# Last key pieces in tiles of their own, and cross queries split around the last key block

### What is the reference?

```python
mixed = jnp.where(vm, x @ v_qkv, x @ l_qkv)
q, k, v = jnp.split(mixed, 3, axis=-1)
q, k, v = (heads(q, NH, HD), heads(k, NH, HD), heads(v, NH, HD))
q, k = apply_rotary(q, k, position_ids, l)
ctx = sdpa(q, k, v, causal=True)
ctx = ctx.transpose(0, 2, 1, 3).reshape(b, l, H)
hidden_states = residual + jnp.where(vm, ctx @ v_dense, ctx @ l_dense)
ci = rms_norm(hidden_states, ln_post_cross_w)
cq = heads(ci @ cq_w, NH, CHD)
ckv = encoder_outputs @ ckv_w
ck, cv = jnp.split(ckv, 2, axis=-1)
...
cctx = sdpa(cq, ck, cv, causal=False)
```

### Which lines change?

In `queries_values_keys` the four key pieces of the last sequence are made in the four tiles of `sq` and rounded into four tiles of `w_hi`, where they wait for no store; the four value stores move behind the key roundings on ScalarE, and the value copies stand between the second and the third rounding. In `projections` the first two of the four query steps are issued ahead of the last, short key block, in every sequence; in the last sequence three of the eight maxima units stand between the third and the fourth query step, and VectorE reduces six of them before it takes the queries' low part.

```diff
--- before.py
+++ after.py
@@ -723,6 +723,16 @@
 
                     return full[:, a - 2, :] if i == B - 1 and a >= 2 else v_nat[:, a % 2, :]
 
+                last_keys = 2 * DT * B - DT
+
+                def rows_tile(o):
+
+                    return sq[:, o - last_keys, :] if o >= last_keys else t1[:, o % 3, :]
+
+                def high_tile(o):
+
+                    return w_hi[:, o - last_keys, :] if o >= last_keys else hi[:, o % 2, :]
+
                 def place(i, part):
 
                     return {0: 0, 1: 2, 2: 1}[part] if i == B - 1 else part
@@ -757,9 +767,9 @@
                             i, j = divmod(o, 2 * DT)
                             dst, k = (qs_d, ks_d)[j // DT], j % DT
                             sp.wait_ge(s["s_rh"], o + 1)
-                            sp.dma_start(dst[turns[i], 0, k * P:(k + 1) * P, :], hi[:, o % 2, :].bitcast(f32)).then_inc(s_uh[o % 2], 16)
+                            sp.dma_start(dst[turns[i], 0, k * P:(k + 1) * P, :], high_tile(o).bitcast(f32)).then_inc(s_uh[o % 2], 16)
                             sp.wait_ge(s["s_rl"], o + 1)
-                            sp.dma_start(dst[turns[i], 1, k * P:(k + 1) * P, :], t1[:, o % 3, :]).then_inc(s_ul[o % 3], 16)
+                            sp.dma_start(dst[turns[i], 1, k * P:(k + 1) * P, :], rows_tile(o)).then_inc(s_ul[o % 3], 16)
 
                         for n in range(SPLIT, NT):
                             g, e, k = GROUPS[n // G], n % G // DT, n % DT
@@ -849,9 +859,11 @@
                         def round_piece(o):
 
                             act.wait_ge(s["s_rp"], o + 1)
-                            if o >= 2:
+                            if o >= last_keys:
+                                act.wait_ge(s["s_wu"], done(B - 1, 0))
+                            elif o >= 2:
                                 act.wait_ge(s_uh[o % 2], 16 * (o // 2))
-                            nc.scalar.activation(hi[:, o % 2, :], t1[:, o % 3, :], ACT.Copy).then_inc(s["s_rh"], 1)
+                            nc.scalar.activation(high_tile(o), rows_tile(o), ACT.Copy).then_inc(s["s_rh"], 1)
 
                         def root(i, n):
 
@@ -882,10 +894,6 @@
                                 nc.scalar.activation(value_tile(i, a), ps[:, bank(3 * i + place(i, 1), a), :], ACT.Copy,
                                                      scale=rs_col[:, a:a + 1])\
                                     .then_inc(s["s_vn"], 1)
-                                if i == B - 1:
-                                    act.wait_ge(s["s_vn"], o + 1)
-                                    act.dma_start(vs_d[turns[i]].rearrange("g p a n -> p a g n")[:, a, :, :],
-                                                  value_tile(i, a).rearrange("p (g n) -> p g n", n=P)).then_inc(s_uv[a % 2], 16)
 
                         for n in range(2 * DT):
                             round_x(0, n)
@@ -912,9 +920,16 @@
                                 round_piece(2 * DT * i + j)
                             if i == B - 1:
                                 keep_plain(i, 1)
-                                for j in range(DT):
-                                    round_piece(2 * DT * i + DT + j)
+                                for j in range(2):
+                                    round_piece(last_keys + j)
                             keep_values(i)
+                            if i == B - 1:
+                                for j in range(2, DT):
+                                    round_piece(last_keys + j)
+                                    for a in range(2 * j - DT, 2 * j - DT + 2):
+                                        act.wait_ge(s["s_vn"], ST * i + a + 1)
+                                        act.dma_start(vs_d[turns[i]].rearrange("g p a n -> p a g n")[:, a, :, :],
+                                                      value_tile(i, a).rearrange("p (g n) -> p g n", n=P)).then_inc(s_uv[a % 2], 16)
                             if i + 1 < B:
                                 for n in range(2 * DT):
                                     round_x(i + 1, n)
@@ -942,9 +957,9 @@
                             for j in range(DT):
                                 o = 2 * DT * i + DT * group + j
                                 pool.wait_ge(s["s_pl"], o + 1)
-                                if o >= 3:
+                                if 3 <= o < last_keys:
                                     pool.wait_ge(s_ul[o % 3], 16 * (o // 3))
-                                nc.gpsimd.tensor_tensor(out=t1[:, o % 3, :], in0=plain[:, j, :], in1=cos_r[:, :], op=ALU.mult)\
+                                nc.gpsimd.tensor_tensor(out=rows_tile(o), in0=plain[:, j, :], in1=cos_r[:, :], op=ALU.mult)\
                                     .then_inc(s["s_t1"], 1)
 
                         add_squares(0)
@@ -1046,12 +1061,12 @@
                                                             op=ALU.mult).then_inc(s["s_t2"], 1)
                                     dve.wait_ge(s["s_t1"], o + 1)
                                     dve.wait_ge(s["s_t2"], o + 1)
-                                    nc.vector.tensor_tensor(out=t1[:, o % 3, :], in0=t1[:, o % 3, :], in1=swapped[:, :], op=ALU.add)\
+                                    nc.vector.tensor_tensor(out=rows_tile(o), in0=rows_tile(o), in1=swapped[:, :], op=ALU.add)\
                                         .then_inc(s["s_rp"], 1)
                                 if j:
                                     dve.wait_ge(s["s_rh"], o)
-                                    nc.vector.tensor_tensor(out=t1[:, (o - 1) % 3, :].bitcast(f32r), in0=t1[:, (o - 1) % 3, :],
-                                                            in1=hi[:, (o - 1) % 2, :].bitcast(f32), op=ALU.subtract).then_inc(s["s_rl"], 1)
+                                    nc.vector.tensor_tensor(out=rows_tile(o - 1).bitcast(f32r), in0=rows_tile(o - 1),
+                                                            in1=high_tile(o - 1).bitcast(f32), op=ALU.subtract).then_inc(s["s_rl"], 1)
 
                         for n in range(2 * DT + 1):
                             if n < 2 * DT:
@@ -1858,6 +1873,8 @@
                             rest_input(b, 3)
                             rest_context(NB * b + 4)
                             rest_keys(b, 3)
+                            if b == B - 1:
+                                find_maxima(last_units[0:6])
                             for c in range(ET):
                                 dve.wait_ge(s["s_qh"], ET * b + c + 1)
                                 nc.vector.tensor_tensor(out=ql[:, c, :], in0=ps[:, Q_BANKS[c], :], in1=qh[:, c, :].bitcast(f32),
@@ -1865,7 +1882,7 @@
                             rest_context(NB * b + 5)
                             if b + 1 < B:
                                 mask_rows(NW * (b + 1) + 3)
-                        find_maxima(last_units)
+                        find_maxima(last_units[6:8])
 
                     @block.tensor
                     def _(pe):
@@ -1954,6 +1971,9 @@
                             if b == 0:
                                 pe.wait_ge(s["s_ws"], NT)
                             for kb in range(NB):
+                                if kb == NB - 1:
+                                    for k in range(2):
+                                        queries(b, k)
                                 pe.wait_ge(s["s_cl"], NB * b + kb + 1)
                                 for kt in tiles_of[kb]:
                                     value_tile(b, kt)
@@ -1964,9 +1984,10 @@
                                         .then_inc(s["s_tot"], 1)
                                 for c in range(ET):
                                     key_unit(b, ET * kb + c)
-                            for k in range(DT):
+                            for k in range(2, DT):
                                 queries(b, k)
-                        fill_maxima(B, last_units)
+                                if b == B - 1:
+                                    fill_maxima(B, last_units[0:3] if k == 2 else last_units[3:])
                 clear(sems)
 
         def cross_side_work(groups, steps, maxima, lead):
```

### Where does the old version spend its time?

One profiled execution on the slowest core, in us unless ns is written; L12 is line 12 of the kernel. 1 busy time (PEld: TensorE's weight loads), 2 busy tenths in 40 slices (PEclk: granted clock), 3 DMA queues, 4 the chain that ended last, 5 costly groups with the idle time before them and its releaser, 6 DMA issues. The chain is left out here.

```text
span 2118.9 us, 32849 instructions
## 1 busy us (share of the span) xinstructions
PE 1991.4 (94%) x12654; PEld 1328.5 (63%) x12654; DVE 1534.8 (72%) x2138; ACT 1008.8 (48%) x1748; POOL 514.4 (24%) x496
## 2 busy tenths in 40 slices
PE   7899998899969997999899999999999899999998
PEld 5688776687845554877634444444434777777786
DVE  5776786788847775767589999999953675766564
ACT  1232313555525554544368888888875132221111
POOL 0321321333401212533102222323222212212111
PEclk9999999899969998999889999999999999999999
DMA  4222021433376662786644535344400433344332
GB/s 143 73 102 82 21 74 37 168 125 126 99 199 173 169 164 77 258 268 223 182 88 94 94 68 100 76 84 88 93 12 17 132 94 110 97 112 113 91 95 62
DMA packets 176330, 237.20 MB, mean 112 GB/s; under 512 B 26730, under 2 KB 106862, under 8 KB 174218
## 3 DMA queue, kind: packets, MB, share of 16 engines
q1 hardware_dynamic: 165904, 222.86, 39.3%
q0 software_dynamic: 7856, 10.90, 1.8%
q10 hardware_dynamic: 2400, 1.12, 0.2%
HBM read 169.80 MB, written 62.91 MB: 110 GB/s over the span
## 5 line engine op out<-in xcount | busy, mean ns | idle before, releaser
L2174 ACT ACTIVATE pT_x<-ps 128x512 f32<-128x512 f32 (+1 forms) x832 | 451.7, 595 | 93.8 <-PE ps L2330 68.0
L2240 DVE TENSOR_REDUCE quarters<-ps 128x2 f32<-128x804 f32 x480 | 454.0, 992 | 45.1 <-PE ps L2280 43.7
L2345 PE MATMUL ps<-pT_x,vx_ring 128*17 128x256 f32 (+1 forms) x3328 | 261.3, 387 | 0.0
L1329 DVE TENSOR_REDUCE row_max_s<-ps 128x1 f32<-128x384 f32 (+3 forms) x176 | 109.5, 633 | 65.4 <-PE ps L1361 64.7
L1301 ACT ACTIVATE pT_s<-ps 128x512 f32<-128x512 f32 (+1 forms) x176 | 96.1, 559 | 113.4 <-PE ps L1386 111.4
L2519 POOL TENSOR_TENSOR sg<-sg,keep_all 128x512 f32<-128x512 f32 (+1 forms) x44 | 69.9, 1589 | 289.3 <-ACT sg L2493 289.3
L114 PE MATMUL ps<-mi_l,w_hi 128*128 128x512 f32 (+1 forms) x352 | 140.1, 398 | 0.0
L113 PE MATMUL ps<-mi_h,w_lo 128*128 128x512 f32 (+1 forms) x352 | 138.6, 394 | 0.0
L112 PE MATMUL ps<-mi_h,w_hi 128*128 128x512 f32 (+1 forms) x352 | 138.3, 393 | 0.0
L2345 PEld LDWEIGHTS ps<-pT_x,vx_ring 128*17 128x17 f32 (+1 forms) x3328 | 55.6, 95 | 110.4 <-issue 71.8
L108 DVE TENSOR_TENSOR w_lo<-w_raw,w_hi 128x512 fp32r<-128x512 f32 (+1 forms) x161 | 117.4, 729 | 5.5
(11 more groups left out here) (380 smaller groups left out, 4949.7 us busy)
## 6 DMA issues: line engine op xcount, KB each, us to landing
qkv_l<-self_q_by_part SPq DMA_DIRECT2D x48, 256.0 KB, 4.4
qkv_h<-self_k_by_part SPq DMA_DIRECT2D x48, 256.0 KB, 6.5
w_raw<-L_xattn_l_gate SPq DMA_DIRECT2D x40, 256.0 KB, 2.9
w_raw<-L_xattn_l_up SPq DMA_DIRECT2D x40, 256.0 KB, 2.9
w_raw<-L_xattn_l_down SPq DMA_DIRECT2D x40, 256.0 KB, 2.8
kx_first<-cross_k_by_part SPq DMA_DIRECT2D x36, 200.2 KB, 6.6
cross_v_by_group<-v_aug SPq DMA_DIRECT2D x16, 442.0 KB, 4.8
vx_ring<-cross_v_by_group SPq DMA_DIRECT2D x16, 442.0 KB, 10.2
```

The costliest lines, as they stand in the source:

```text
L1329: nc.vector.tensor_reduce(out=row_max[:, g % 2, j:j + heads, q], in_=heads_of(bank, heads, (q + 1) * P), axis=AX.X, op=ALU.max)\
L2174: nc.scalar.activation(pT[0:kn, u % 3, j, :], ps[0:kn, 5 + v % 3, :], ACT.Exp, scale=SCALE)\
L2240: nc.vector.tensor_reduce(out=quarters[:, g % 2, pair, :, q, quarter], in_=ps[:, at:at + 2, 0:MAXW], axis=AX.X, op=ALU.max)\
L2345: last = nc.tensor.matmul(ps[j * HD:j * HD + CHD + 1, 4, queries], v_r[0:kn, g % RING, kt, j, :], pT[0:kn, u % 3, j, queries], start=kt == ...
```

### What were the times without the change?

| | |
|---|---|
| median of 3 runs | 2122.74 us |
| profiled execution, span in the trace | 2120.68 us, 2118.9 us |
| PE busy over the span | 94% |
| end of the self projections: PE's wait before the first self-attention matmul | 15.5 us |
| same stage, store of a key piece: issue to landing, median | 4.6 us (high), 3.7 us (low) |
| cross query stores: issue to landing, min/median/max | 2.3/3.8/4.3 us |
| mean granted clock, 568 to 586, 586 to 601, 601 to 620 us | 1.00, 0.60, 0.50 |

### What did the forecast say?

With PE busy 94% of the span, little could be won except where two stages drain: 2.3 us (self projections) + 1.7 us (projections) = 4.0 us off 2122.74, so 2118.7 us, range 2115.0 to 2121.8 us.

### What happened to the run time?

Run time stayed within half a per cent, down by 0.22%.

The changed kernel takes 2116.76 us, the median of 9 runs (2114.72 to 2119.36), against 2121.92 us for the kernel before in the same 9 rounds (2119.92 to 2126.50). The ratio is 0.9978 with a 95% interval of 0.9970 to 0.9986, so 4.7 us are gained (2121.92 x 0.0022), between 3.0 and 6.4 us; the two medians lie 5.2 us apart. The profiled execution took 2118.26 us with a span of 2116.5 us, 2.4 us shorter than the span of before.

A forecast was written before the change was run, and what follows sets the result against it.

The forecast's parts named there:

- The bound of that drain: End of the self projections: the DMA engines bound the end, idle only some 1.5 us between two full stretches.
- The term for this drain: End of the self projections: same bytes without the idle gap end about 2 us earlier, 3 if packed better; taken as 2.3 us.
- The step on what opens the drain: Self projections: without GpSimd's 7.91 us wait for a store, all value stores can be issued 4 to 5 us earlier.
- The end of the projections: Query steps fill PE's 3.11 us wait, reductions begin some 6 us earlier; gain 1.2 to 2 us, taken as 1.7 us.
- The other three sequences: Projections, sequences before the last: the new order only swaps work on a busy PE; nothing expected.

### Why the prediction held, and where its steps missed

The forecast was 2118.7 us, 4.0 us below the kernel before, with a range of 2115.0 to 2121.8 us. The measured 2116.76 us lies in it, and the measured gain is 4.7 us (3.0 to 6.4). That the sum came so near is in part luck, since both of its terms were too small for the pair of traces and the longer stage behind the first drain was not in it. Its chances, 0.47 for a gain over 0.2% and 0.49 for within 0.2%, were fair for a result of 0.22% whose interval, 0.14% to 0.30%, holds the border.

**The main cause** of the gain is the drain at the end of the self projections, where TensorE stands still until the last key and value stores have landed. The cause is that stores are issued earlier and fill a stretch in which the DMA engines stood idle. The time from the copy of the last keys out of PSUM to the next stage's first load fell from 25.1 to 25.2 us (three kernels with the old code there) to 21.5 to 22.4 us (three with the new code). With this part of the change alone the kernel gained 4.5 us (2.5 to 6.4), as much as the whole change did.

**The bound of that drain was right.** The prediction said that the DMA engines bound its end, since they stood idle only some 1.5 us near 591 us and were full before and behind. The trace after shows them full without a break from 578 to 597 us. The Trainium skill, in "DMA: Bandwidth & Descriptors", section "Issuing engines are not separate DMA queues", says that transfers issued by several engines run on the same 16 DMA engines, and that issuing from several saves only issue time. The trace agrees: with the new tiles alone SyncE issued its last key store 15.5 us behind the copy of the last keys, and with the value stores moved forward on ScalarE too it did so 16.3 to 17.7 us behind it in three kernels. In the changed kernel the data of that store were ready at 592.37 us, but SyncE's two issues in front of it took 1.17 and 1.29 us (0.66 and 0.44 us before), and it went out at 594.71 us. So the last key store, no longer a value store, ended the stage.

**Its size was too small.** The term for this drain was 2.3 us; the traces give 3.2 us (the mean of 25.16 us to the mean of 21.93 us). The prediction read an idle gap of some 1.5 us and the engines full again from about 592.5 us. But the DMA view of before shows them part idle until 593.7 us (1, 0, 0, 5, 6 and 6 tenths from 590.2 us, and one slice of 4 tenths before). Added up, the idle shares are an estimated 2.6 us. The other 0.6 us are no more than the scatter of kernels with the same code there (21.5 to 22.4 us). The engines did not run denser: full slices with stores moved some 350 GB/s on average in both kernels, an estimate from the views.

**The step on what opens the drain missed.** The prediction put GpSimd's wait of 7.91 us for a store, in front of the last key piece, at the head of the chain. With the old tiles and that wait back (7.98 us), and only ScalarE's order changed, the drain took 22.46 us; with only the tiles changed it took 23.24 us. So removing the wait was not needed for most of the gain, and the two edits do not add: each fills the same idle stretch of the DMA engines, the order wholly and the tiles in part, 2.7 and 1.9 us alone and 3.2 us together. These are single traces, and what the tiles add to the order, 0.5 us, is within their scatter.

**The end of the projections** was forecast at 1.7 us: reductions that begin 6 us earlier (5.9 us in the trace), end near 1051 us (1050.56), and a last query store near 1049.5 us (1049.03) that closes the stage at 1053.3 us. The order of events came as told. The match of that last time with the next stage's first load at 1053.32 us is luck: the prediction gave the store 3.8 us to landing and counted nothing behind it, while it landed after 2.5 us, near 1051.5 us, and the first load went out 1.8 us later. Before, the last reduction ended at 1054.45 us and the first load came 1.5 us behind it. The forecast thus set a landing against the end of a reduction and came out short. The worth of this part is less firm. The tail, from the rounding of the last sequence's first cross inputs to the next stage's first load, took 23.3, 25.7 and 22.8 us in three profiled kernels with the new code and 26.5, 25.6, 24.9, 25.1 and 25.0 us in five with the old: means 23.9 and 25.4 us, so about 1.5 us. Timed alone, this part gave 0.6 us, with an interval from 2.5 us faster to 1.3 us slower, which cannot tell 1.5 us from nothing. That it gains anything in the median run is therefore argued from traces, not shown by the timing. The 3.2 us that the first pair of traces seemed to show here were partly luck: the granted clock stayed at 1.00 from 1030 to 1045 us in the changed kernel, and in the kernel with this part alone it was 0.52 from 1040 to 1045 us, and the tail was 25.67 us. The clock also bears on the old order. In all five kernels with it TensorE waited 2.5 to 3.2 us for a bank here and the granted clock then fell, for 3.4 to 6.8 us at half clock (before: 0.62 and 0.70 in the two stretches of 5 us from 1035 us). With the new order its longest wait here was 1.2 to 1.8 us, and the clock fell behind it in one kernel of three. Whether the new order keeps the clock up, or three traces happened to fall so, is not shown.

**The other three sequences** were forecast to give nothing. From the first dense matmul of that stage to the last sequence's cross inputs it took 187.12 us before and 187.96 us after. The five kernels with the old code there spread from 185.99 to 188.23 us and the three with the new code from 184.71 to 187.96 us; no gain or loss can be told from this.

**A loss that the prediction did not have: self-attention, the stage behind the drain, gets longer.** That TensorE's clock is the reason is argued, not shown. PE falls to half clock in the drain and comes back to full clock only 25.9 us behind the restart, the next stage's first load, before the change, and 28.9 us behind it after. Over seven kernels that were traced, all but the one with extra matmuls in the old drain and each with its own time at half clock between 25.9 and 29.7 us, the next stage is longer by 0.49 us for each us more: 241.63 us at the short end and 243.51 us at the long end. All but 0.4 us of these differences lie in its first 47 us. The two kernels with the old drain took 241.63 and 242.58 us there, the five with a shorter one 242.19 to 243.51 us, on average 0.8 us more. The two old ones differ by as much between themselves, so the 0.8 us is a rough figure. With it, about 2.4 of the 3.2 us in the drain stay. The Trainium skill, in "TensorE: Matmul & The Clock Gate", section "Terms", puts the penalty of a throttled stretch at its time x (1 - K/N), half of it at half clock, and the slope over these seven agrees with it. It did not hold everywhere: with 13 us of extra matmuls in the old drain only 20.4 us ran at half clock behind the restart, by that page an estimate of (25.9 - 20.4) x 0.5 = 2.8 us saved, and the stage took 241.30 us, 0.3 us less. The 7 us at full clock lay where PE was busy 5.26 of them and did no more matmuls than at half clock (26 against 25). So the loads of the first heads, or another cause in those first 47 us, is not ruled out for the 0.8 us.

**The sum.** 2.4 us from the first drain and 1.5 us from the second make 3.9 us by the traces, inside the measured 3.0 to 6.4 us and next to the 4.0 us forecast: the first term was too small, and the 0.8 us behind the restart, which the forecast did not have, took most of that back. The timing of the self projections' part alone, 4.5 us (2.5 to 6.4), lies above the 2.4 us of the traces. Its own profiled execution had a span 6.0 us shorter than that of the kernel before, and 2.6 us of this lie behind the first dense matmul of the projections, in code that is the same in both.

What stays open: the worth of the projections' part in the timed runs, and the 2 us between the timing and the traces of the self projections' part. Both are of the size by which single executions of the same code differ.

### What carries over to other kernels?

At the end of a stage that waits for its stores, look at the DMA view of the last 20 us first: idle slices there are what can be won, part-idle ones counted in. Two edits that get stores issued earlier compete for the same slices, so their gains need not add up: 1.9 and 2.7 us made 3.2 us here. A wait of 8 us on one engine ahead of those stores was worth only what it left idle on the DMA engines. When a new last event is set against an old one, compare both at the next stage's first instruction. To split a gain of some tenths of a per cent, measure stretches between two fixed instructions over several kernels that share the code, since one pair of traces shows phases of the clock as if they were the change's.

### What did the runs show of the hardware that was not expected?

A shorter drain did not bring full clock back sooner behind the restart: it took 25.9 and 27.4 us with the old drain and 27.3 to 29.7 us with a shorter one. Restarts between 596.7 and 600.9 us all saw it return between 624.0 and 628.0 us.

The granted clock differs between executions of the same order of work: from 1040 to 1045 us it was 1.00 in the changed kernel and 0.52 in the one with the projections' part alone, after waits of PE of 1.72 and 1.76 us just before, and the tail differed by 2.4 us.

Full clock brought no more work at the start of self-attention: 26 matmuls in 7 us at 1.00 against 25 at 0.50. The clock then fell between 607 and 608 us although PE had been kept busy until 599 us and was busy 5.26 of the 7 us from 600 us on.

The DMA engines, busy in 9 tenths or more of every slice, moved 190 to 250 GB/s in many slices while the first heads' loads ran, and up to 413 GB/s in others; a share near 1.0 did not tell the rate. SyncE's issue of one key store took 1.29 us with the engines full, against 0.44 us in the kernel before.
